# A four-layer graph kernel: the last records stored by two engines, attention opened on 24 chunks, and half of the last layer's edges read with one-hots

**Profile.** How to read it: one execution, slowest core, us unless ns; L and a number is a source line. 1 busy time by engine, 2 the same in 40 slices (tenths; PEclk the granted TensorE clock), 3 DMA queues, 4 the chain that set the end, 5 groups by cost and what they waited for, 6 DMA issues and landing times. The chain is left out here.

```text
span 1135.4 us, 15107 instructions
## 1 busy us (share of the span) xinstructions
PE 612.2 (54%) x3134; PEld 452.2 (40%) x3134; DVE 723.7 (64%) x1750; ACT 410.1 (36%) x935; POOL 477.7 (42%) x589
## 2 busy tenths in 40 slices
PE   0187666665114583298283385196787663096330
PEld 0065444443013342244262263174566442076330
DVE  2668999999925695797997544557534555512117
ACT  0279777773005212003284543044442003283000
POOL 1124445445554076008870047200037772077760
PEclk9998887776555595598696555556898777597555
DMA  6957798883252032001110011000133220000003
GB/s 254 427 195 266 308 357 347 337 346 122 53 125 72 5 81 70 1 1 31 39 34 1 3 26 48 19 2 25 54 110 87 79 76 23 2 2 2 2 0 148
DMA packets 41678, 118.73 MB, mean 105 GB/s; under 512 B 19446, under 2 KB 29148, under 8 KB 36324
## 3 DMA queue, kind: packets, MB, share of 16 engines
q1 hardware_dynamic: 17076, 79.02, 18.0%
q0 software_dynamic: 19168, 30.18, 9.4%
q10 hardware_dynamic: 5328, 8.39, 2.0%
HBM read 107.20 MB, written 15.71 MB: 108 GB/s over the span
## 5 line engine op out<-in xcount | busy, mean ns | idle before, releaser
L1038 POOL DMA_INDIRECT l_rows<-table,l_rec_next x80 | 105.6, 1320 | 95.6 <-PE bank L1314 72.2
L1575 POOL DMA_INDIRECT far_rows<-table,l_rec x64 | 65.2, 1018 | 139.1 <-issue 138.8
L1713 POOL DMA_INDIRECT far_rows<-table,l_rec x80 | 83.6, 1045 | 73.2 <-issue 73.2
L1505 DVE TENSOR_TENSOR acc<-acc,bank 128x264 f32 (+1 forms) x160 | 57.2, 358 | 31.7 <-PE bank L1314 24.7
L1038 POOL DMA_INDIRECT hbuf<-table,l_rec_next x48 | 49.3, 1027 | 57.3 <-PE bank L1314 38.4
L671 POOL DMA_DIRECT2D table<-row x32 | 18.1, 565 | 114.6 <-ACT row L455 65.8
L1607 PE MATMUL bank<-far_rows,l_place 128*128 128x256 f32 x128 | 44.7, 524 | 33.6 <-DVE acc L1652 18.7
L1810 DVE TENSOR_TENSOR l_masked<-l_hot,far_rows 128x128 f32<-128x128 f32 x20 | 5.1, 289 | 86.8 <-DMA far_rows<-table,l_rec 86.5
L1652 DVE TENSOR_TENSOR acc<-acc,bank 128x256 f32 x80 | 33.7, 421 | 41.5 <-issue 21.9
L567 PE MATMUL bank<-W0T,row 128*128 128x272 f32 x128 | 49.8, 526 | 11.6 <-ACT row L457 11.6
L1774 PE MATMUL bank<-l_masked,far_rows 128*128 128x32 f32 x160 | 31.0, 364 | 44.6 <-DVE l_masked L1810 44.6
(11 more groups left out here) (346 smaller groups left out, 1959.2 us busy)
## 6 DMA issues: line engine op xcount, KB each, us to landing
adj_rows<-in_adj_dram SPq DMA_DIRECT2D x12, 2048.0 KB, 11.8
hbuf<-in_adj_dram SPq DMA_DIRECT2D x8, 2048.0 KB, 10.8
acc<-in_adj_dram SPq DMA_DIRECT2D x8, 2048.0 KB, 12.7
gathered_rows<-in_adj_dram SPq DMA_DIRECT2D x4, 2048.0 KB, 7.8
table<-row POOLq DMA_DIRECT2D x32, 136.0 KB, 6.5
nT<-_L_gnn_neigh_turned_dram ACTq DMA_DIRECT2D x16, 256.0 KB, 12.9
x<-in_x_dram ACTq DMA_DIRECT2D x3, 1024.0 KB, 10.7
table<-far_rows SPq DMA_DIRECT2D x3, 1024.0 KB, 3.8
```

The source lines that it names most:

```text
L1038: self.nc.gpsimd.indirect_dma_start(self.chunks[c], None, self.table[:, :], bass.IndirectOffsetOnAxis(ap=self.rec[:, c, W_J:W_J + 1].bitca ...
L1505: nc.vector.tensor_tensor(mine, mine, bank_sum[c % 4][:, 0:hw], ALU.add).then_inc(q["merged"], 1)
L1575: nc.gpsimd.indirect_dma_start(G[j][:, u * D:(u + 1) * D], None, table[:, :], bass.IndirectOffsetOnAxis(ap=rec[:, u, W_J:W_J + 1].bitcast( ...
L1713: nc.gpsimd.indirect_dma_start(G[:, j * GROUP + u:j * GROUP + u + 1], None, table[:, :], bass.IndirectOffsetOnAxis(ap=rec[:, u, W_J:W_J + ...
```

**Timings so far.**

| | before |
|---|---|
| median of 3 runs | 1134.61 us (1132.47 to 1136.10) |
| the profiled execution's own time | 1137.01 us |
| its span | 1135.4 us |
| VectorE busy | 723.7 us (64%) |
| TensorE busy, matmuls | 612.2 us (54%) |
| GpSimd busy | 477.7 us (42%) |
| ScalarE busy | 410.1 us (36%) |
| mean granted TensorE clock | 0.70 of full speed |

**Computes.**

```python
h = relu(layernorm(x)); x = x + L0(h, adj)   # attention of 8 heads, batch norm, relu
h = relu(layernorm(x)); x = x + L1(h, adj)   # attention on neighbour rows
h = relu(layernorm(x)); x = x + L2(h, adj)   # mean of the neighbours, two products, relu
h = relu(layernorm(x)); x = x + L3(h, adj)

def L3(h, adj):
    s = adj @ h[:, 0]                        # one number for each node
    return relu(h @ w_self.T + s[:, None] * sum(w_neigh, axis=1)[None, :])
```

**Modification.** In the scan, the record buffers of the last two quads, their counts and the positions of their chunks are kept beyond the scan's block. SyncE stores the last quad but one and the blank chunks, ScalarE the last quad; nobody waits in the scan for these stores to land, but the attention's load of chunks 24 to 39 does. GpSimd gathers 18 chunks in the scan and 22 in the attention. In the first pass of layer 0, VectorE takes the first 24 chunks' records by themselves, makes their one-hots, and only then waits for the rest; TensorE turns the rows after the sixth set.

In the last layer a pass gathers 20 chunks (`recs[0]`). For the other 20 the column of 4096 numbers is loaded as 32 rows of 128, and split in three BF16 parts. A one-hot of the upper part of the neighbour's number is turned by TensorE (`pick_of`), copied by ScalarE (`keep_picks`) and multiplied with the column's rows (`choose`); VectorE then multiplies with a one-hot of the lower part and sums. All values are split in three BF16 parts, so the sums are BF16 matmuls of 96 columns in place of FP32 ones of 32. The first pass stands by itself, with the picks and choices woven into the work on the 32 tiles (12 tiles first, then 4 tiles for each of five sets), and the later passes in a loop. The core of the diff, without the lines that it takes away:

```diff
--- before.py
+++ after.py
...
+                sp.wait_ge(q["begin_ready"], 1)
+                sp.wait_ge(q["record_ready"], B - 1)
+                sp.sem_inc(m.tick, 1)
+                sp.reg_mov(m.sp_last[1], 0)
+                store_last(sp, m, edges, 0, *m.sp_last)
+                sp.wait_ge(q["consts"], 2)
+                sp.sem_inc(m.tick, 1)
+                sp.reg_load(m.sp_last[0], m.last_begin[0:1, 2:3])
+                for extra_chunks in range(0, SPARE, QUAD * HALF):
+                    if extra_chunks:
+                        sp.reg_add(m.sp_last[0], m.sp_last[0], QUAD * HALF)
+                    at = sp.snap(m.sp_last[0], min_val=0, max_val=MAX_CHUNKS - QUAD * HALF)
+                    sp.dma_start(edges[:, bass.ds(at, QUAD * HALF), :], m.blank[:, :, :]).then_inc(m.last_in[0], 16)
+                sp.reg_add(m.sp_last[1], m.sp_last[1], SPARE // (QUAD * HALF))
...
+                act.wait_ge(q["record_ready"], B)
+                act.sem_inc(m.tick, 1)
+                act.reg_mov(m.act_last[1], 0)
+                store_last(act, m, edges, 1, *m.act_last)
...
-                    first_gathers(pool, m, g, 0, EARLY)
+                    first_gathers(pool, m, g, 0, IN_SCAN)
...
+IN_SCAN = 18
 EARLY = 24
...
+def store_last(eng, m, edges, k, at_chunk, stored, count):
+
+
+    b = len(QUADS) - 2 + k
+    eng.reg_load(at_chunk, m.last_begin[0:1, k:k + 1])
+    for i in range(len(QUADS[b])):
+        eng.reg_load(count, m.last_counts[b % 2][0:1, i:i + 1])
+        with eng.Fori(0, eng.snap(count, min_val=1, max_val=HALF)) as c:
+            at = eng.snap(at_chunk, min_val=0, max_val=MAX_CHUNKS - PAD)
+            eng.dma_start(edges[:, bass.ds(at, 1), :], m.last_recs[b % 2][:, bass.ds(c + i * HALF, 1), :]).then_inc(m.last_in[k], 16)
+            eng.reg_add(at_chunk, at_chunk, 1)
+            eng.reg_add(stored, stored, 1)
...
                     if not folded:
+                        sp.wait_ge(m.last_in[0], sp.snap(m.sp_last[1]) * 16)
+                        sp.sem_inc(m.tick, 1)
+                        sp.wait_ge(m.last_done, 1)
                         g.load_first(sp, EARLY, PASS)
...
                     if not folded:
+                        first_gathers(pool, m, g, IN_SCAN, EARLY)
                         first_gathers(pool, m, g, EARLY, PASS)
...
+                    if not folded:
+                        act.wait_ge(m.last_in[1], act.snap(m.act_last[1]) * 16)
+                        act.sem_inc(m.last_done, 1)
...
+                        parted = first and not folded
+                        if not parted:
+                            keep_rows()
                         for i in range(sets):
+                            if parted and i == EARLY // GROUP:
+                                keep_rows()
...
+                        if opening:
+                            pe.wait_ge(g.rec_in, 32 if folded else 16)
+                            pe.sem_inc(m.tick, 1)
+                        if folded or not opening:
+                            rows_turned()
...
                             turns(0, 6)
+                            if opening:
+                                pe.wait_ge(g.rec_in, 32)
+                                pe.sem_inc(m.tick, 1)
+                                rows_turned()
                             scores_turned(0)
...
+                        early_sets = EARLY // GROUP if parted else 0
+                        if parted:
+                            dve.wait_ge(g.rec_in, 16)
+                            s.done(nc.vector.tensor_copy(rec[:, 0:EARLY, :], g.rec[:, 0:EARLY, :]))
+                            s.wait()
+                            for i in range(early_sets):
+                                place_of(i)
+                        dve.wait_ge(g.rec_in, it * 16 + 32)
+                        dve.sem_inc(m.tick, 1)
+                        chunk0 = EARLY if parted else 0
+                        nc.vector.tensor_copy(rec[:, chunk0:PASS, :], g.rec[:, chunk0:PASS, :]).then_inc(q["copied"], 1)
+                        dve.wait_ge(q["copied"], it + 1)
+                        dve.sem_inc(m.tick, 1)
+                        nc.vector.tensor_copy(rows_f[:, 0:PASS * heads].rearrange("p (c h) -> p c h", h=heads),
+                                              words[:, :, H_ROW:H_ROW + 1].broadcast_to([P, PASS, heads])).then_inc(q["rows_ready"], 1)
+                        for i in range(early_sets, sets):
+                            place_of(i)
...
+        def opening(tile, pick_of, choose):
+
+            for T in range(before):
+                tile(T)
+            T = before
+            for k in range(SETS2):
+                pick_of(k)
+                for i in range(2):
+                    tile(T + i)
+                choose(k)
+                for i in range(2, 4):
+                    tile(T + i)
+                T += 4
...
+                        pool.wait_ge(q["values_taken"], it + 1)
+                        pool.sem_inc(m.tick, 1)
+                        for c in range(PAD2):
+                            nc.gpsimd.indirect_dma_start(
+                                G[:, c:c + 1], None, table[:, :],
+                                bass.IndirectOffsetOnAxis(ap=recs[0][:, c, W_J:W_J + 1].bitcast(U32), axis=0),
+                                bounds_check=N - 1, oob_is_err=False).then_inc(landed, 16)
...
+                def keep_picks(it, k):
+                    act.wait_ge(q["picked"], it * SETS2 + (k + 1))
+                    nc.scalar.activation(picks[k % 2][:, :], bank_pick[0:NT, :], ACT.Copy).then_inc(q["picks_kept"], 1)
...
+                def pick_of(it, k):
+                    if k == 0:
+                        pe.wait_ge(q["hot_ready"], it + 1)
+                    else:
+                        pe.wait_ge(q["picks_kept"], it * SETS2 + k)
+                    for u in range(GROUP):
+                        c = k * GROUP + u
+                        last = nc.tensor.matmul(bank_pick[0:NT, u * P:(u + 1) * P], hot_a[:, c * NT:(c + 1) * NT], m.ident_h[:, :], start=True, stop=True)
+                    last.then_inc(q["picked"], 1)
+
+                def choose(it, k):
+                    pe.wait_ge(q["picks_kept"], it * SETS2 + (k + 1))
+                    if k >= 2:
+                        pe.wait_ge(q["used"], it * SETS2 + (k - 1))
+                    for u in range(GROUP):
+                        for part in range(3):
+                            last = nc.tensor.matmul(bank_chosen[k % 2][:, u * P:(u + 1) * P], picks[k % 2][:, u * P:(u + 1) * P],
+                                                    column_s[:, part * P:(part + 1) * P], start=(part == 0), stop=(part == 2))
+                    last.then_inc(q["chosen"], 1)
+
+                def columns(it):
+                    for b in (1, 0):
+                        pe.wait_ge(q["masked"], it * 2 + (2 - b))
+                        for c in range(PAD2):
+                            last = nc.tensor.matmul(column, place[b][:, c * P:(c + 1) * P], masked[b][:, c * 3 * NT:(c + 1) * 3 * NT],
+                                                    start=False, stop=False)
+                    last.then_inc(q["columns_done"], 1)
+
                 with pe.register("l3_passes") as passes:
...
+                    n = total_passes(pe, passes)
+                    turn(0)
+                    pe.wait_ge(q["column_split"], 1)
+                    opening(tile, lambda k: pick_of(0, k), lambda k: choose(0, k))
+                    columns(0)
+                    with pe.Fori(1, n) as it:
+                        for k in range(SETS2):
+                            pick_of(it, k)
+                            choose(it, k)
+                        columns(it)
...
+                    def rows_of(b):
+                        half = recs[b][:, :, :].bitcast(BF16)
+                        for k in range(SETS2):
+                            s.done(nc.vector.tensor_tensor(grouped(place[b][:, k * GROUP * P:(k + 1) * GROUP * P], P),
+                                                           m.iota_row_h[:, None, :].broadcast_to([P, GROUP, P]),
+                                                           half[:, k * GROUP:(k + 1) * GROUP, H_ROW:H_ROW + 1].broadcast_to([P, GROUP, P]), ALU.is_equal))
+                        mine = tile_f[:, b * PAD2:(b + 1) * PAD2]
+                        s.done(nc.vector.tensor_tensor(grouped(hot[b], NT), m.iota_row[:, None, 0:NT].broadcast_to([P, PAD2, NT]),
+                                                       each_chunk(mine).broadcast_to([P, PAD2, NT]), ALU.is_equal))
+
+                    def mask(b, values):
+                        parts = value_s[:, :].rearrange("p (c k) -> p c k", k=3)
+                        s.done(split3(nc, s, each_chunk(values), parts.rearrange("p c (k o) -> p c k o", o=1), each_chunk(value_rest[:, :])))
+                        s.wait()
```

(161 more changed lines are left out.)

84 lines of the change are left out of this document (38 added, 46 removed).

**Forecast.** The prediction took GpSimd's gathers to bound the last layer, and its second pass still after the change. From 1134.6 us it took 30 for the last layer and 5 for attention's opening: 1100 us, range 1091 to 1109 us.

**After the run.** The kernel now needs 2.2% less time.

| | before | after |
|---|---|---|
| median of 4 runs | 1134.96 us (1132.47 to 1136.10) | 1109.93 us (1107.31 to 1111.62) |
| ratio, with its 95% interval | | 0.9781 (0.9762 to 0.9800) |
| the profiled execution's own time | 1137.01 us | 1107.31 us |
| its span | 1135.4 us | 1105.7 us |
| VectorE busy | 723.7 us | 754.8 us |

The change makes the kernel 25 us faster. So the traces are compared stage by stage.

What follows compares the result with a forecast made beforehand.

Steps and rivals of the forecast that it cites:

- The term of the last layer: Last layer with its gathers halved: its end at 1078 where it was 1107.7, so 30 us saved.
- the second pass stays bound by GpSimd: Last layer, second pass: GpSimd's 26 us of gathers still set the pace, VectorE's work taking about as long.
- The 27: VectorE's work per last-layer pass: comparisons, products and sums of 128x512 at about 0.69 us each, some 27 us.
- the first pass gives its values back 53 us after the layer's start: Last layer, first pass: gathered values given back near 1044 on the trace's clock, not near 1023.
- The wait for the split column, 2 us: Last layer, first pass: waiting for the split column adds 2 us.
- The picks and choices: Last layer, first pass: picks and choices between the tiles, where TensorE is full, add about 6 us.
- such a stall: Last layer: the chain of picks (TensorE, ScalarE, TensorE, VectorE) stalls the woven tiles; time about 1140 us.
- Its price for the doubling, 40 us: Last layer: at double the 1.25 us a tile, the first pass gives back 40 us later.
- its other terms: Last layer, first pass: tiles done near 1031, picks and choices 6 us, split column 2 us, values back near 1044.
- twenty gathers take 26 us: Last layer: the 40 gathers left on GpSimd take 26 us in each of two passes.
- the end costs 6 to 7 us after landing: Last layer's end: 3 us for split and mask, then 3 to 4 us of matmuls and the reduction.
- the attention opens 5 us earlier: Scan's end: with 8 stores on each of two engines, attention opens about 5 us before 333.14; most should stay.

**Why the prediction missed by a little.**

Forecast were 1100 us, between 1091 and 1109; measured were 1109.93, a gain of 25.0 us and not 35. The direction held, and so did the main mechanism, a last layer whose gathers are halved and whose second pass GpSimd still bounds. The term of the last layer was mis-sized, above all by the time at which its first pass gives its values back.

**The main cause of the gain, and of its limit.** The last layer's 80 gathers, 1.3 us apart, became 40, the other 40 being read with one-hots, and this part of the change alone made the kernel 1.6% faster (1117.42 us for 1136.14). From the first gather's start to the last one's end it took 107.7 us before; now 87.5 us, which are 27.2 and 29.9 us of gathers with 30.3 us between in which GpSimd stands still. So 50.6 us of gathering went away and 30.3 came back as a new wait. The gathered half of the first pass has landed by about 1013 us, but VectorE masks it behind the chosen half, and the last choice stands behind tile 30 of 32. With the gathered half masked as soon as it had landed, and nothing else moved but the order in which TensorE adds the two halves, the kernel took 1101.46 us; with the picks begun after 4 tiles in place of 12 it took 1103.15.

**That the second pass stays bound by GpSimd: right.** VectorE waited 9.07 us for the gathers at its end. With the gathers early, VectorE's own pass took 26.1 us from its first copy to the last mask, forecast at 27, and it became the bound. The 27 were said to be operations of 128x512 at 0.69 us, but a pass has 25 of these, 17 us; the rest are comparisons of 128x640, the masks and small steps, which the forecast did not name.

**That the first pass gives its values back 53 us after the layer's start (at 1044 on the clock of before): the step that failed.** Measured were 60.9 us (1041.83 - 980.97). The wait for the split column, 2 us, was right (TensorE waited 1.85). The picks and choices, which TensorE makes between the tiles, were priced at 6 us in all. A group of four tiles took 7.06 us with them and 4.7 without (tiles follow each other every 1.18 us), 2.35 us for each of five groups, so 11.8. The timeline of the changed kernel shows the parts of the first group, 0.40 us of picks, 0.84 us of choices, and a wait; the matmuls by themselves make 6.2 us in five groups:

```profile
1000.04 0.40 PE L1854 MATMUL bank<-ident_h,l_hot_a 128*32 128x128 bf16 x4
...
1000.47 0.59 ACT L1811 ACTIVATE l_picks<-bank 32x512 bf16<-32x512 f32 x1 [1.23 <-PE bank L1854]
1000.97 0.58 ACT L1792 ACTIVATE l_hb<-x,shift,rstd 128x256 f32<-128x256 f32 x1
...
1001.61 0.44 PE L1833 MATMUL bank<-ident,l_hb 128*128 128x128 f32 x2 [1.17 <-ACT l_hb L1792]
...
1004.02 0.84 PE L1863 MATMUL bank<-l_column_s,l_picks 32*128 32x128 bf16 x12
...
1007.11 0.40 PE L1854 MATMUL bank<-ident_h,l_hot_a 128*32 128x128 bf16 x4
```

ScalarE waits 1.23 us for the picks and copies them before it makes the next tile's operand, so TensorE stands still for 1.17 us in every group. The forecast had named such a stall as the way to a slower end, at double the time of a tile; four woven tiles took 1.5 times what four others did (7.06 for 4.7 us). Its price for the doubling, 40 us, counts all 32 tiles at 1.25 us, where 20 are woven, so 25. Behind the last choice come 8.7 us of VectorE (1033.1 to 1041.8); the forecast gives no term for them, and what its other terms leave is an estimate of 7.4 us (1044 less 1031, 6 and 2, with 2.4 for the two tiles that stand behind the last choice).

**That twenty gathers take 26 us: too little by 4 in the second pass.** By the rows of the kernel before, 1.05 us busy and 0.30 idle each, twenty take 27 us and eighty 108 (107.7 in its trace), not 26 and 104. Here they took 29.9 us (1041.83 to 1071.77), since five of them took 1.37 to 1.64 us in place of 1.00, most beside the comparisons, and one took 2.44 us beside a multiplication of 128x1920. They lay on the path; those of the first pass did not. VectorE's instructions there read two tensors from SBUF. The Trainium skill, "GPSIMD Engine Reference", section 1 (Specifications), says that GpSimd's SBUF interfaces are shared with VectorE and contended by its instructions with two SBUF inputs. The trace agrees in part: the slow gathers lie beside such instructions, but others beside them took 1.00 us, as the one at 1043.13. With one of the two inputs of the comparisons changed from BF16 to FP32 the slow gathers beside them stayed (1.50 and 1.63 us). When the gathers were begun earlier, ahead of the comparisons, most took 1.00 us and the row 28.7; no run took VectorE's work away.

**That the end costs 6 to 7 us after landing: nearly right.** It was 5.0 us (1073.46 to 1078.46), and 5.3 with the reduction itself.

**That the attention opens 5 us earlier because ScalarE is done near 323 or 324: right in size, incomplete in its reason.** ScalarE was done at 323.9 and attention opened 7.0 us earlier, with 5.5 left at the copy of the second pass's records; alone this part measured 4.4 us. But with the stores split and all 24 gathers in the scan, attention opened at 333.60 us, near the 333.14 of before, and the kernel took 1119.67 us. GpSimd's row of gathers in the scan is by itself enough to hold the opening, and the forecast named only the stores. The row ended at 327.0 before and at 320.3 after. The last gather of the scan in the kernel before:

```profile
326.00 1.00 POOL L1038 DMA_INDIRECT gathered_rows<-table,l_rec_next  x1 [0.30 <-issue]
```

In that kernel SyncE issued its stores until 326.7 and then waited for them to land, so which engine came last there is not shown; nor is it shown in the changed kernel, which opens 5.9 us after GpSimd's last gather and 2.3 us after ScalarE's last store. That the gathers of layer 0 end when they did was right (355.8 for 356.5).

In one sum: 30 us were forecast for the last layer and 18.9 came (7.9 us lost by the late return and 3.9 by slower gathers, less about 1 that the tail gave back); 5 were forecast for the opening and 4 to 6 came.

**What to carry to other kernels.**

When the work of the bounding engine is halved, look for what lets it go on between its halves: a buffer that is given back behind the slower half of a pass turns the saved work into a wait; here moving that release alone took the kernel from 1109.93 to 1101.46 us, with no instruction made faster. Work woven between two engines that take turns costs their hand-over too, so price a group by the wait that it adds and not by its matmuls. And before work is split to bring a barrier forward, look at every engine that reaches it late: here the split of one engine's stores gave nothing while another still issued its gathers, and whether the shorter row of gathers would have been enough without the split was not tried.

**What the runs showed of the hardware.**

- Most gathers issued by GpSimd start 1.30 us apart, each 1.00 us. Beside VectorE's comparisons of 128x512 single ones took 1.4 to 1.6 us, in FP32 as in BF16, and beside a multiplication of 128x1920 (2.16 us) 2.44 us.
- Attention opened 5.8 to 6.7 us after the last gather issued in the scan had ended, in all eight traces; after ScalarE's last store it was 2.3 us in the changed kernel. How much of the 6 us is the barrier, how much GpSimd's own end, and which engine came last in each kernel stay open.
- The same stretch of code, from layer 0's second pass to the last layer, took 565.9 to 572.7 us in the eight profiled executions, so close to 7 us of a difference between two traces can come from where nothing was changed.
